# Decoder layer on one core: self-attention scores from a head's own 32 rows in place of masked queries

## The chip, the core and the metric

The kernel runs on 1 core of one Trainium2 chip. The metric is the device time of one execution in microseconds (us); lower is better. The kernel before takes 1143.13 us, the median of 3 runs.

## The reference: what is computed

A decoder layer on x of shape 8 x 256 x 128: self attention, cross attention to a context of 512 tokens, and a mixture of 8 experts, each followed by a residual sum and a layer norm. The change touches the self attention alone. It has 16 heads of 8 channels, a causal mask and float32 throughout:

```python
q = split_heads(jnp.einsum('bsd,kd->bsk', x, q_proj_weight))
k = split_heads(jnp.einsum('bsd,kd->bsk', x, k_proj_weight))
scores = jnp.einsum('bhtc,bhkc->bhtk', q, k) * scale
scores = jnp.where(causal, scores, -jnp.inf)
attn = jax.nn.softmax(scores, axis=-1)
out = jnp.einsum('bhtk,bhkc->bhtc', attn, v)
```

## The kernel before

One program for five engines: TensorE (PE), VectorE (DVE), ScalarE (ACT), GpSimd (POOL), and SyncE for transfers. The stages follow one another: self attention over 8 batches, cross attention, experts. Each engine gets its own list of steps, made by `Order`: a step has a kind, a count per batch and a due time in units of a head, and the steps of neighbouring batches interleave. Semaphores join the engines; within an engine instructions run in the order written. A bank of PSUM goes in turn to every kind of product (`banks`), and PE waits until the reader of the bank's earlier content is done.

For a batch, x is transposed (kind T) and split by ACT and DVE into a high and a low part that add up to the full value, so that PE can work in the faster float32r form on the rounded parts. Queries and keys (Q, K) are made four heads at a time (`HG`): the weights `aq_hi`, `aq_lo`, `ak_hi`, `ak_lo` hold the 8 channels of a head four times over, and three products with the parts of x give 128 rows, 32 of them for each head. ACT rounds them (L496), and DVE combines rounded and full value with a factor of 0 or -1 from `part` per row (L562, L568), so that each of the four copies is a high or a low part. The product over a head's 32 rows then gives the score to full precision.

In the 128 rows of `k_parts` and `q_parts` before, the four copies are the outer index: copy r of head j stands in rows 32 r + 8 j to 32 r + 8 j + 7. So a head's rows are scattered, and POOL writes for each head a copy of the queries in which all other heads' rows are zero (kind Q_HEAD, L458), by a multiplication with a column of `head_of`. PE multiplies that copy with all 128 rows of the keys (kind S, L653), two products of 256 columns a head, one for each half of the queries.

Behind a head's scores, DVE masks them and takes the row maximum (L578), ACT makes exponentials and sums (L506), PE transposes the probabilities (kind PT, L659, three transposes), ACT and DVE in turn copy them from PSUM (L513, L585), and PE multiplies four heads' probabilities with their values (kind PV, L677). These last products write 32 rows each: they use 128 rows by 32 columns of the array, where all others use 128 by 128. The reciprocal sums are widened on POOL (kind WIDE, L473), transposed on PE (L685) and multiplied in by DVE (L601); OUT (L692) closes the batch. POOL also splits the weights of the cross attention in pieces (kind SPLIT, L465, L467) while the self attention runs.

Due times of PE around the scores, in units of a head:

```python
"S": (SH, -0.5), "PT": (SH, 4.75), "K": (SG, -3.5), "Q": (SG, -4), "V": (1, 2),
```

Of the kernel before, what the change touches and what calls it, by code (L numbers as in the profile page):

```python
# [25 lines left out]
ALU = mybir.AluOpType  # L26
ACT = mybir.ActivationFunctionType
AX = mybir.AxisListType
F32 = mybir.dt.float32
F32R = mybir.dt.float32r  # L30
# [3 lines left out]
P = 128  # L34
# [81 lines left out]
def wait(engine, semaphore, count):  # L116

    if not isinstance(count, int) or count > 0:
        engine.wait_ge(semaphore, count)
# [189 lines left out]
def self_attention(nc, sem, sb, ps, m, mem):  # L309


    B, S, D, T, C, CT, KT = m.B, m.S, m.D, m.T, m.C, m.CT, m.KT
    SH, SD, SG, INNER = m.SH, m.SD, m.SG, m.INNER
    ident, state, gb = m.ident, m.state, m.gb
# [3 lines left out]
    HG = SH // SG  # L318
# [5 lines left out]
    def bank(s, n=BANK, at=0):  # L324
        return ps[:, s, at:at + n]
# [7 lines left out]
    wo_pad = sb(mem, "wo_pad", [P, SH, 32])  # L333
    wo_t = sb(mem, "wo_t", [P, SG, D])
    part = sb(mem, "part", [P, 2])
    head_of = sb(mem, "head_of", [P, HG])
    causal = sb(mem, "causal", [P, S])
    xt_hi = sb(mem, "xt_hi", [P, 2, S], F32R)
    xt_lo = sb(mem, "xt_lo", [P, 2, S], F32R)
    round_kq = sb(mem, "round_kq", [P, 2, S], F32R)  # L340
    k_parts = sb(mem, "k_parts", [P, SG, S], F32R)
    q_parts = sb(mem, "q_parts", [P, 2, S], F32R)
    q_head = sb(mem, "q_head", [P, 4, S], F32R)
    vals = sb(mem, "vals", [P, 2, T, SH, 32])
    masked = sb(mem, "masked", [P, MASKED, PV_COLS])
    spare = sb(mem, "spare", [P, MASKED])
# [17 lines left out]
    full = {k: sem(f"a_{k}_full") for k in ("T", "K", "Q", "V", "S", "PT", "R", "OUT")}  # L364
    xh_done, x_ready = sem("a_xh_done"), sem("a_x_ready")
    kh_done, k_ready = sem("a_kh_done"), sem("a_k_ready")
    qh_done, q_ready = sem("a_qh_done"), sem("a_q_ready")
    q_head_ready = sem("a_q_head_ready")
    v_ready = sem("a_v_ready")
    masked_ready = sem("a_masked_ready")  # L370
    exp_done = sem("a_exp_done")
# [9 lines left out]
    def taken(kind, batch, i):  # L381
# [22 lines left out]
        "EXP": (SH, 3), "PT": (SH // 2, 6.75), "K": (SG, -1.75), "Q": (SG, -3), "R": (SG, 11.25),  # L404
        "T": (1, -3.5), "TX": (1, -4), "TC": (1, -3.75)}, only=FIRST_CROSS)
    pool_order = Order(B, SH, {
        "Q_HEAD": (SH, 1.25), "WIDE": (SG, 10.75), "SPLIT": (3, 5.5, 5)})
    banks = Turns(pe_order, (*full, *FIRST_CROSS), BANKS, 4)

    x_rows = m.x.rearrange("b (j p) d -> b p j d", p=P)  # L410
# [29 lines left out]
    def gpsimd(pool, between=None):  # L440
        pool.memset(ident[:, :], 0.0).then_inc(consts, 1)
        pool.memset(causal[:, :], 0.0).then_inc(consts, 1)
        pool.memset(m.ones[:, :], 1.0).then_inc(consts, 1)
        pool.wait_ge(consts, 3)
        pool.affine_select(out=ident[:, :], in_=ident[:, :], compare_op=ALU.not_equal, fill=1.0,
                           base=0, pattern=[[-1, P]], channel_multiplier=1).then_inc(consts, 1)

        pool.affine_select(out=causal[:, P:S], in_=causal[:, P:S], compare_op=ALU.is_ge, fill=BIG,
                           base=0, pattern=[[-1, P]], channel_multiplier=1).then_inc(consts, 1)

        splits = ((m.wk_hi, m.wk_lo, raw_kv, 0), (m.wv_hi, m.wv_lo, raw_kv, INNER), (m.wq_hi, m.wq_lo, raw_q, 0))

        def emit(kind, b, par, i):
            if kind == "Q_HEAD":
                g = i // HG
                pool.wait_ge(q_ready, b * SG + g + 1)
                wait(pool, full["S"], b * SH + i - 3)
                pool.tensor_tensor(q_head[:, i % 4, :], q_parts[:, g % 2, :].bitcast(F32),  # L458
                                   head_of[:, i % HG:i % HG + 1].broadcast_to([P, S]),
                                   ALU.mult).then_inc(q_head_ready, 1)  # L460
            if kind == "SPLIT":
                hi, lo, whole, at = splits[i]
                cols, src = bass.ds(b * P, P), whole[:, bass.ds(b * P + at, P)]
                pool.wait_ge(loaded_kv, 32)
                pool.tensor_copy(hi[:, cols], src).then_inc(cross_hi, 1)  # L465
                pool.wait_ge(cross_hi, b * 3 + i + 1)
                pool.tensor_tensor(lo[:, cols], src, hi[:, cols].bitcast(F32), ALU.subtract).then_inc(cross_lo, 1)  # L467
            if kind == "WIDE":
                n = b * SG + i
                wait(pool, full["R"], n - 1)  # L470
                pool.wait_ge(rsum_ready, n + 1)
                src = rsum[:, i % 2, :, :].rearrange("p t h -> p (t h)").unsqueeze(2)
                pool.tensor_tensor(rsum_wide[:, i % 2, :, :, :].rearrange("p t h c -> p (t h) c"),  # L473
                                   m.ones[:, :].rearrange("p (a c) -> p a c", c=32),
                                   src.broadcast_to([P, T * HG, 32]), ALU.mult).then_inc(wide_ready, 1)
        pool_order.run(emit, between)
# [44 lines left out]
    def vector(dve, between=None):  # L521
        count = [0]

        def link(instruction):
            count[0] += 1
            instruction.then_inc(setup, 1)
            dve.wait_ge(setup, count[0])

        dve.memset(wo_pad[:, :, :], 0.0)
        dve.memset(vals[:, :, :, :, :], 0.0)  # L530
        link(dve.memset(part[:, :], 0.0))
        for rows, col in ((slice(32, 64), 0), (slice(96, 128), 0), (slice(64, 96), 1), (slice(96, 128), 1)):
            last = dve.memset(part[rows, col:col + 1], -1.0)
        link(last)
        dve.wait_ge(consts, 5)

        link(dve.tensor_reduce(head_of[:, :], ident[:, :].rearrange("p (q j c) -> p j q c", q=4, j=HG),
                               AX.XY, ALU.add))
        dve.wait_ge(loaded_w, 64)
        link(dve.tensor_copy(wo_pad[:, :, 0:SD], raw[:, 3, :].rearrange("p (h c) -> p h c", h=SH)))  # L540
        dve.wait_ge(wt_hi_done, 1)
# [7 lines left out]
        def emit(kind, b, par, i):  # L549
# [14 lines left out]
                                         op0=ALU.mult, op1=ALU.add).then_inc(k_ready, 1)  # L564
            if kind == "Q":
                dve.wait_ge(qh_done, b * SG + i + 1)
                wait(dve, q_head_ready, b * SH + HG * (i - 1))
                dve.scalar_tensor_tensor(out=q_parts[:, i % 2, :], in0=round_kq[:, 1, :].bitcast(F32),  # L568
                                         scalar=part[:, 1:2], in1=bank(banks.place("Q", b, i), S),
                                         op0=ALU.mult, op1=ALU.add).then_inc(q_ready, 1)  # L570
            if kind == "S":
                n, s, r = b * SH + i, banks.place("S", b, i), i % MASKED
# [8 lines left out]
            if kind == "PT":  # L581
                g, h = 2 * i // HG, 2 * i + 1
# [27 lines left out]
    def tensor(pe, cross, between=None):  # L610
        pe.wait_ge(consts, 4)
        pe.wait_ge(loaded_w, 64)
        for i in range(2):
            for r in range(4):
                nc.tensor.transpose(ps[:, i, :].rearrange("p (g r c) -> p g r c", g=SG, r=4)[:, :, r, :],
                                    raw[:, i, :], ident[:, :])
        nc.tensor.transpose(bank(2, P), raw[:, 2, :], ident[:, :]).then_inc(wt_full, 1)
        def emit(kind, b, par, i):
            if kind in full or kind in FIRST_CROSS:
                s = banks.place(kind, b, i)  # L620
# [5 lines left out]
            if kind == "T":  # L626
                pe.wait_ge(loaded_x, 16 * (b + 1))
                for j in range(T):
                    last = nc.tensor.transpose(bank(s, P, j * P), x_in[:, par, j, :], ident[:, :])
# [10 lines left out]
            if kind == "V":  # L640
                wh, wl = wv_hi[:, :], wv_lo[:, :]
                for t in range(T):
# [4 lines left out]
                    last = nc.tensor.matmul(o, xl, wh, start=False, stop=True)  # L647
                last.then_inc(full["V"], 1)
            if kind == "S":
                pe.wait_ge(k_ready, b * SG + i // HG + 1)  # L650
                pe.wait_ge(q_head_ready, b * SH + i + 1)
                for j in range(T):
                    last = nc.tensor.matmul(bank(s, S, j * S), q_head[:, i % 4, j * P:(j + 1) * P],  # L653
                                            k_parts[:, i // HG, :], start=True, stop=True)
                last.then_inc(full["S"], 1)
            if kind == "PT":
                pe.wait_ge(exp_done, T * (b * SH + i + 1))
# [9 lines left out]
            if kind == "PV":  # L667
# [6 lines left out]
                for kt, lo in ((0, 0), (1, P)):  # L674
                    for j in range(HG):
                        h = i * HG + j
# [927 lines left out]
```

## Time and profile before

| | |
|---|---|
| median of 3 runs | 1143.13 us (1143.12 to 1143.51) |
| span of the profiled execution | 1141.7 us |
| PE, share of the span | 96% |
| DVE | 77% |
| ACT | 64% |
| POOL | 47% |

The span goes from the first to the last instruction of the profiled execution; what the runs have beyond it lies before and after. Shares are means over stages with different limits. A busy PE is not a PE at its peak: the ends of matmuls are modelled, and a matmul's time includes a part that overlaps the next one, so the distance between starts tells more than a duration. "PEld" is PE's weight load, which goes on beside its products.

### The profile page before, as it was taken

The numbers are of one execution on the slowest core, as the hardware profiler recorded it, in microseconds if no ns is written. First come the engines' busy times: TensorE is split into PE (matmuls) and PEld (weight loads), VectorE is DVE, ScalarE is ACT, GpSimd is POOL, SyncE is SP. The second block draws the span as 40 slices with busy tenths as digits, with TensorE's granted clock in tenths as the row PEclk, the third lists the DMA queues.
The fourth block names the chain that finished last, engine by engine and source line by source line (L and its number), as shares of the span: only waits on it lengthen the run. The fifth ranks groups of instructions, "written<-read, shape, count | busy, mean of one in ns | idle before, by whom it ended". The sixth has DMA issues, their size and how long they took to land.

```text
span 1141.7 us, 27503 instructions
## 1 busy us (share of the span) xinstructions
PE 1099.8 (96%) x8781; PEld 946.0 (83%) x8781; DVE 881.5 (77%) x2789; ACT 735.3 (64%) x1755; POOL 538.2 (47%) x881
## 2 busy tenths in 40 slices
PE   6999988999999999999999999999999999999997
PEld 6888876788887887887888888788888887999997
DVE  7999998877787777777877878877878776655555
ACT  6999997767666766766665775665767565322221
POOL 4666774544564365446456445544644432410101
PEclk9999999999999999999999999999999999999999
DMA  2000011000000000000000000000000003000000
GB/s 93 7 7 11 7 44 37 3 11 1 1 1 11 1 1 11 1 1 11 2 1 1 11 2 1 1 1 2 1 2 1 2 1 91 8 10 6 6 11 11
DMA packets 14684, 12.39 MB, mean 11 GB/s; under 512 B 1360, under 2 KB 13648, under 8 KB 14416
## 3 DMA queue, kind: packets, MB, share of 16 engines
q1 hardware_dynamic: 14128, 10.43, 3.1%
q8 instruction: 75, 1.23, 0.5%
q14 instruction: 65, 0.53, 0.2%
q10 hardware_dynamic: 416, 0.20, 0.1%
HBM read 9.57 MB, written 1.05 MB: 9 GB/s over the span
## 4 chain that ended last, share of the span: by engine, by line
PE 63%; POOL 7%; issue 4%; ACT 1%; DVE 1%; POOLq 0%; DVEq 0%; ACTq 0%
PE ps L1163 12%; PE ps L1152 12%; PE ps L1146 11%; PE ps L1568 5%; POOL xk_parts L890 3%; PE ps L1549 3%; PE ps L1550 3%; PE ps L1551 3%; PE ps L1178 3%; PE ps L1136 2%; PE ps L1137 2%; PE ps L1138 2%; PE ps L1171 2%; PE ps L1118 2%; PE ps L1120 1%
## 5 line engine op out<-in xcount | busy, mean ns | idle before, releaser
L890 POOL TENSOR_TENSOR xk_parts<-k_raw,xk_parts 64x768 fp32r<-64x768 f32 x128 | 236.0, 1844 | 313.2 <-DVE xk_parts L1009 310.5
L1033 DVE CUSTOM_DVE_ANT_0 xmasked<-ps,bar 128x768 f32<-128x768 f32 x256 | 244.2, 954 | 4.3 <-issue 0.6
L946 ACT ACTIVATE xprobs<-xmasked,xlow 128x768 f32<-128x768 f32 x256 | 238.2, 931 | 1.3 <-DVE xlow L1033 1.0
L1146 PE MATMUL ps<-xk_parts,xq_parts 128*128 128x512 f32 (+1 forms) x1024 | 232.7, 349 | 2.8 <-ACT k_raw L926 1.5
L1152 PE MATMUL ps<-ident,xprobs 128*128 128x128 f32 x1536 | 215.1, 276 | 5.6 <-DVE xlow L1033 5.4
L1146 PEld LDWEIGHTS ps<-xk_parts,xq_parts 128*128 128x128 f32 x1024 | 173.7, 189 | 29.0 <-ACT k_raw L926 3.2
L1152 PEld LDWEIGHTS ps<-ident,xprobs 128*128 128x128 f32 x1536 | 168.8, 140 | 15.3 <-DVE xlow L1033 10.2
L1163 PE MATMUL ps<-xprobs_t,xvals 128*64 128x256 f32 x1536 | 179.9, 383 | 1.1 <-issue 1.1
L1163 PEld LDWEIGHTS ps<-xprobs_t,xvals 128*64 128x64 f32 x1536 | 104.8, 137 | 57.9 <-issue 11.9
L1038 DVE COPY xprobs_t<-ps 128x768 f32<-128x768 f32 x128 | 121.6, 950 | 2.0 <-PE ps L1152 2.0
L926 ACT ACTIVATE k_raw<-ps 128x768 f32<-128x768 f32 x64 | 52.0, 812 | 102.5 <-PE ps L1120 89.6
L1364 ACT ACTIVATE xvals<-ps 128x512 f32<-128x512 f32 x71 | 42.3, 598 | 114.0 <-PE ps L1551 112.8
L506 ACT ACTIVATE probs<-masked,low 128x128 f32<-128x128 f32 (+1 forms) x256 | 115.4, 464 | 0.0
L113 DVE MEMSET xspare<- 128x1 f32 x256 | 15.1, 59 | 128.5 <-issue 109.5
L952 ACT ACTIVATE xprobs_t<-ps 128x768 f32<-128x768 f32 x128 | 103.2, 806 | 1.5
L1476 DVE TENSOR_TENSOR xvals<-ps,xvals 128x512 f32<-128x512 f32 x71 | 49.0, 692 | 68.0 <-ACT xvals L1364 68.0
L958 ACT ACTIVATE xrsum_t<-ps 128x256 f32<-128x256 f32 x64 | 24.6, 385 | 112.5 <-PE ps L1171 112.5
L458 POOL TENSOR_TENSOR q_head<-q_parts,head_of 128x256 fp32r<-128x256 f32 x128 | 76.7, 616 | 37.5 <-DVE q_parts L568 37.5
L578 DVE CUSTOM_DVE_ANT_0 masked<-ps,causal 128x128 f32<-128x128 f32 (+1 forms) x256 | 79.3, 352 | 0.0
L938 ACT ACTIVATE xvals<-ps 128x768 f32<-128x768 f32 x64 | 52.0, 812 | 40.9 <-PE ps L1138 40.9
L1568 PE MATMUL ps<-w_down,xvals 128*128 128x128 f32 x568 | 74.7, 275 | 0.5 <-DVE xvals L1476 0.5
L1009 DVE CAST xk_parts<-k_raw 64x768 fp32r<-64x768 f32 x128 | 70.2, 548 | 1.2 <-ACT k_raw L926 1.2
(246 smaller groups left out, 2531.4 us busy)
## 6 DMA issues: line engine op xcount, KB each, us to landing
ctx_in<-in_ctx SPq DMA_DIRECT2D x8, 256.0 KB, 3.4
w_rest<-in_L_ffn_w SPq DMA_DIRECT2D x2, 768.0 KB, 5.7
raw_kv<-in_L_xattn_Wkv SPq DMA_DIRECT2D x1, 1024.0 KB, 5.3
out<-state SPq DMA_DIRECT2D x8, 128.0 KB, 1.8
x_in<-in_x SPq DMA_DIRECT2D x7, 128.0 KB, 2.1
raw_q<-in_L_xattn_Wq SPq DMA_DIRECT2D x1, 512.0 KB, 6.1
wout<-in_L_xattn_Wout SPq DMA_DIRECT2D x1, 512.0 KB, 3.9
keep_all<-in_mask_BxS_bk SPq DMA_DIRECT2D x1, 512.0 KB, 5.1
```

The costliest lines, as they stand in the source:

```text
L458: pool.tensor_tensor(q_head[:, i % 4, :], q_parts[:, g % 2, :].bitcast(F32), head_of[:, i % HG:i % HG + 1].broadcast_to([P, S]), ALU.mult) ...
L506: nc.scalar.activation(probs[:, i % 4, lo:hi], masked[:, r, lo:hi], ACT.Exp, scale=-1.0, bias=low[:, r, j:j + 1], accum_out=sums[:, g % 2, ...
L578: dve.tensor_tensor_reduce(masked[:, r, lo:hi], bank(s, hi - lo, j * S), causal[:, S - (hi - lo):S], 1.0, 3e38, ALU.add, ALU.min, low[:, r ...
L890: pool.tensor_tensor(k_parts[dst, i // 2 % 2, h, :], k_raw[src, :], k_parts[src, i // 2 % 2, h, :].bitcast(F32), ALU.subtract).then_inc(k_ ...
L946: nc.scalar.activation(probs[:, i % 4, :], masked[:, i % 4, :], ACT.Exp, scale=-1.0, bias=low[:, i % 4:i % 4 + 1], accum_out=sums[:, pair ...
L952: nc.scalar.activation(probs_t[:, i % 4, :, 0, :], slot(slots.place("PT", b, 2 * i), KEYS).rearrange("p (k t) -> p k t", k=KT), ACT.Copy). ...
L1033: dve.tensor_tensor_reduce(masked[:, i % 4, :], slot(slots.place("S", b, i), KEYS), bar[:, par, :], 1.0, 3e38, ALU.add, ALU.min, low[:, i ...
L1038: dve.tensor_copy(probs_t[:, i % 4, :, 1, :], slot(slots.place("PT", b, 2 * i + 1), KEYS).rearrange("p (k t) -> p k t", k=KT)).then_inc(pt ...
L1146: last = nc.tensor.matmul(slot(s, hi - lo, lo), q_parts[:, pair % 2, h, part, t * P:(t + 1) * P], k_parts[:, pair % 2, h, lo:hi], start=pa ...
L1152: last = nc.tensor.transpose(slot(s, P, j * P), probs[:, i % 4, j * P:(j + 1) * P], ident[:, :])
L1163: last = nc.tensor.matmul(ps[h * XD:(h + 1) * XD, O_BANK + i % 2, 0:S], vals[:, i // 2 % 2, j, c:c + XD], probs_t[:, (2 * i + h) % 4, j, : ...
L1568: last = nc.tensor.matmul(slot(s, D, j * D), hidden[:, i % 3, k * S + j * P:k * S + (j + 1) * P], w_down[:, i, k, :], start=(k == 0), stop ...
```

## The change

The weights are laid out with the head as the outer index (the transposes of the set-up write `(h r c)` in place of `(g r c)`), so that copy r of head j now stands in rows 32 j + 8 r to 32 j + 8 r + 7, and a head's 32 rows are adjacent. PE takes a head's scores as products over these 32 rows of `q_parts` and `k_parts`, and the masked copies, their tile and their semaphore are gone. `part` now changes value every 8 rows; it is made on DVE by a reduction of the identity (`picks`) and four subtractions, which wait for POOL's identity. The queries' buffer on DVE is released by finished score products.

```diff
-    head_of = sb(mem, "head_of", [P, HG])
+    picks = sb(mem, "picks", [P, 4])
...
-    q_head = sb(mem, "q_head", [P, 4, S], F32R)
...
-    q_head_ready = sem("a_q_head_ready")
...
-        "Q_HEAD": (SH, 1.25), "WIDE": (SG, 10.75), "SPLIT": (3, 5.5, 5)})
+        "WIDE": (SG, 10.75), "SPLIT": (3, 5.5, 5)})
...
-            if kind == "Q_HEAD":
-                g = i // HG
-                pool.wait_ge(q_ready, b * SG + g + 1)
-                wait(pool, full["S"], b * SH + i - 3)
-                pool.tensor_tensor(q_head[:, i % 4, :], q_parts[:, g % 2, :].bitcast(F32),
-                                   head_of[:, i % HG:i % HG + 1].broadcast_to([P, S]),
-                                   ALU.mult).then_inc(q_head_ready, 1)
...
+        dve.wait_ge(consts, 5)
+
+        quarters = ident[:, :].rearrange("p (j r c) -> p r j c", j=HG, r=4)
+        dve.tensor_reduce(picks[:, :], quarters, AX.XY, ALU.add)
         link(dve.memset(part[:, :], 0.0))
-        for rows, col in ((slice(32, 64), 0), (slice(96, 128), 0), (slice(64, 96), 1), (slice(96, 128), 1)):
-            last = dve.memset(part[rows, col:col + 1], -1.0)
-        link(last)
-        dve.wait_ge(consts, 5)
-
-        link(dve.tensor_reduce(head_of[:, :], ident[:, :].rearrange("p (q j c) -> p j q c", q=4, j=HG),
-                               AX.XY, ALU.add))
+        link(dve.tensor_tensor(part[:, 0:1], part[:, 0:1], picks[:, 1:2], ALU.subtract))
+        dve.tensor_tensor(part[:, 1:2], part[:, 1:2], picks[:, 2:3], ALU.subtract)
+        link(dve.tensor_tensor(part[:, 0:1], part[:, 0:1], picks[:, 3:4], ALU.subtract))
+        link(dve.tensor_tensor(part[:, 1:2], part[:, 1:2], picks[:, 3:4], ALU.subtract))
...
-                wait(dve, q_head_ready, b * SH + HG * (i - 1))
+                wait(dve, full["S"], b * SH + HG * (i - 1))
...
-                nc.tensor.transpose(ps[:, i, :].rearrange("p (g r c) -> p g r c", g=SG, r=4)[:, :, r, :],
+                nc.tensor.transpose(ps[:, i, :].rearrange("p (h r c) -> p h r c", h=SH, r=4)[:, :, r, :],
...
-                pe.wait_ge(q_head_ready, b * SH + i + 1)
-                for j in range(T):
-                    last = nc.tensor.matmul(bank(s, S, j * S), q_head[:, i % 4, j * P:(j + 1) * P],
-                                            k_parts[:, i // HG, :], start=True, stop=True)
+                pe.wait_ge(q_ready, b * SG + i // HG + 1)
+                own = slice(32 * (i % HG), 32 * (i % HG) + 32)
+                for j in range(T):
+                    last = nc.tensor.matmul(bank(s, S, j * S), q_parts[own, i // HG % 2, j * P:(j + 1) * P],
+                                            k_parts[own, i // HG, :], start=True, stop=True)
```

The lines of the kernel after the change lie 7 to 9 lower: L646 is the scores' line there, L652 the transposes', L670 the value products'.

On PE, in the middle of the self attention: transposes of probabilities, the scores of the next head, the value products of four heads and the next transposes. Before:

```order
L659 MATMUL ps<-ident,probs 128x128 [waits a_exp_done,a_masked_ready]
L659 MATMUL ps<-ident,probs 128x128 x2
L653 MATMUL ps<-k_parts,q_head 128x256 [waits a_q_head_ready,a_k_ready,a_pt_dve]
L653 MATMUL ps<-k_parts,q_head 128x256
L677 MATMUL ps<-probs_t,vals 32x256 [waits a_v_ready,a_pt_dve,a_heads_ready,a_pt_act,a_weights]
L677 MATMUL ps<-probs_t,vals 32x256 x3
L677 MATMUL ps<-probs_t,vals 32x128 x4
L659 MATMUL ps<-ident,probs 128x128 [waits a_exp_done,a_q_ready]
```

And now:

```order
L652 MATMUL ps<-ident,probs 128x128 [waits a_exp_done,a_masked_ready]
L652 MATMUL ps<-ident,probs 128x128 x2
L646 MATMUL ps<-k_parts,q_parts 128x256 [waits a_q_ready,a_k_ready,a_pt_dve]
L646 MATMUL ps<-k_parts,q_parts 128x256
L670 MATMUL ps<-probs_t,vals 32x256 [waits a_v_ready,a_pt_dve,a_heads_ready,a_pt_act,a_weights]
L670 MATMUL ps<-probs_t,vals 32x256 x3
L670 MATMUL ps<-probs_t,vals 32x128 x4
L652 MATMUL ps<-ident,probs 128x128 [waits a_exp_done,a_q_ready]
```

The order is the same; the scores read `q_parts` and wait for it, and no longer for POOL's copy. Their width is shown as that of the output; that they now take 32 rows of the operands is in the diff.

On POOL, from one piece of the cross weights to the next, in the second batch. Before:

```order
L465 CAST wv_hi<-raw_kv 128x128
L467 TENSOR_TENSOR wv_lo<-raw_kv,wv_hi 128x128
L473 TENSOR_TENSOR rsum_wide<-ones,rsum 128x256
L458 TENSOR_TENSOR q_head<-q_parts,head_of 128x256 x4
L473 TENSOR_TENSOR rsum_wide<-ones,rsum 128x256
L458 TENSOR_TENSOR q_head<-q_parts,head_of 128x256
L465 CAST wq_hi<-raw_q 128x128
L467 TENSOR_TENSOR wq_lo<-raw_q,wq_hi 128x128
L458 TENSOR_TENSOR q_head<-q_parts,head_of 128x256 x3
L473 TENSOR_TENSOR rsum_wide<-ones,rsum 128x256
```

And now:

```order
L456 CAST wv_hi<-raw_kv 128x128
L458 TENSOR_TENSOR wv_lo<-raw_kv,wv_hi 128x128
L464 TENSOR_TENSOR rsum_wide<-ones,rsum 128x256 x2
L456 CAST wq_hi<-raw_q 128x128
L458 TENSOR_TENSOR wq_lo<-raw_q,wq_hi 128x128
L464 TENSOR_TENSOR rsum_wide<-ones,rsum 128x256
```

All copies of the queries are gone from between the splits and the widened reciprocals, whose order stays.

## Rows read from the trace of the kernel before

**Rows 1.** The page, parts 1 and 2: engines, and 40 slices.

```profile
PE 1099.8 (96%) x8781; PEld 946.0 (83%) x8781; DVE 881.5 (77%) x2789; ACT 735.3 (64%) x1755; POOL 538.2 (47%) x881
...
ACT  6999997767666766766665775665767565322221
...
PEclk9999999999999999999999999999999999999999
```

**Rows 2.** Table of windows: batches 3, 6, 7, 8, busy time by engine.

```profile
core 0: us, PE busy (x) PEld busy (x) DVE busy (x) ACT busy (x) POOL busy (x), PEclk, DMA share, GB/s
...
47.32:68.54 21.22, 20.23 (x202) 17.58 (x200) 19.48 (x108) 20.86 (x87) 13.89 (x27) 1.00 0.03 7
...
111.00:132.67 21.67, 20.12 (x199) 17.26 (x198) 20.38 (x114) 20.98 (x87) 14.08 (x28) 1.00 0.04 9
...
132.67:154.96 22.29, 21.16 (x205) 17.87 (x203) 20.47 (x113) 20.95 (x86) 17.61 (x46) 1.00 0.08 24
...
154.96:180.00 25.04, 21.61 (x205) 18.00 (x204) 21.94 (x115) 22.20 (x89) 16.98 (x36) 1.00 0.09 29
```

**Rows 3.** Waits, first 260 us; then batches 3 and 4.

```profile
PE ps L653 <- POOL q_head L458: 2.0, 3, 1.1
...
POOL q_head L458 <- DVE q_parts L568: 8.0, 8, 1.5
...
PE ps L637 <- DVE xt_lo L557: 1.6, 2, 0.8
```

**Rows 4.** Timeline (start, length, engine, line): scores between transposes.

```profile
94.06 0.49 PE L659 MATMUL ps<-ident,probs 128*128 128x128 f32 x3
...
94.30 0.48 PE L653 MATMUL ps<-k_parts,q_head 128*128 128x256 f32 x2
...
94.52 0.35 PEld L659 LDWEIGHTS ps<-ident,probs 128*128 128x128 f32 x3
...
94.63 0.49 PE L659 MATMUL ps<-ident,probs 128*128 128x128 f32 x3
```

**Rows 5.** Timeline: scores before and transposes after value products.

```profile
96.33 0.47 PE L653 MATMUL ps<-k_parts,q_head 128*128 128x256 f32 x2
...
96.73 0.59 PEld L677 LDWEIGHTS ps<-probs_t,vals 128*32 128x32 f32 x16
...
96.73 0.86 PE L677 MATMUL ps<-probs_t,vals 128*32 128x256 f32 x16
...
97.52 0.31 PEld L659 LDWEIGHTS ps<-ident,probs 128*128 128x128 f32 x3 [0.20 <-issue]
...
97.52 0.55 PE L659 MATMUL ps<-ident,probs 128*128 128x128 f32 x3
```

**Rows 6.** Timeline, PE: three query products after a wait.

```profile
90.74 0.36 PE L637 MATMUL ps<-xt_hi,aq_hi 128*128 128x256 f32 x1 [0.81 <-DVE xt_lo L557]
...
90.94 0.28 PE L638 MATMUL ps<-xt_lo,aq_hi 128*128 128x256 f32 x1
...
91.05 0.28 PE L639 MATMUL ps<-xt_hi,aq_lo 128*128 128x256 f32 x1
```

**Rows 7.** Timeline, PE: 16 output products and the scores behind them.

```profile
172.82 2.02 PE L692 MATMUL ps<-wo_t,heads_t 128*128 128x128 f32 x16
...
174.60 0.48 PE L653 MATMUL ps<-k_parts,q_head 128*128 128x256 f32 x2
```

**Rows 8.** The page, part 5: the masked copies.

```profile
L458 POOL TENSOR_TENSOR q_head<-q_parts,head_of 128x256 fp32r<-128x256 f32 x128 | 76.7, 616 | 37.5 <-DVE q_parts L568 37.5
```

**Rows 9.** Timeline at the start: keys on DVE, the first scores.

```profile
11.39 0.48 DVE L562 SCALAR_TENSOR_TENSOR k_parts<-round_kq,part,ps 128x256 fp32r<-128x256 f32 x1 [0.16 <-ACT round_kq L496]
...
12.07 0.77 PE L653 MATMUL ps<-k_parts,q_head 128*128 128x256 f32 x2 [1.14 <-POOL q_head L458]
```

**Rows 10.** Timeline at the start: DVE's reduction, and its wait for ACT.

```profile
3.97 0.28 DVE L537 TENSOR_REDUCE head_of<-ident 128x4 f32<-128x128 f32 x1
...
7.35 0.69 DVE L542 SCALAR_TENSOR_TENSOR aq_lo<-ps,aq_hi 128x512 fp32r<-128x512 f32 x1 [2.70 <-ACT aq_hi L482]
```

## The prediction

> **What bounds the kernel now.** I read the page first: the 40 slices. Over the whole span TensorE (PE) is the busiest engine with 96%, but ScalarE (ACT) stands at 9 in slices 2 to 6, falls to 7 and lower from slice 7 on, and these slices are the self attention, the first 190 us or so; only there does the change touch anything [rows 1]. Then the table of windows, cut at the start of each batch (each cast of a batch's transposed tokens on ACT). A batch of 16 heads takes 21.22 us in the middle of the stage, with ACT busy for 20.86, PE for 20.23, DVE for 19.48 and POOL for 13.89 [rows 2]. So ACT is the bound there, with 0.36 us a batch to spare; PE comes close behind, and POOL, which the change relieves, is far from it. The chain of waits doesn't reach back into this stage, so it has to be read from windows, waits and the timeline.
>
> How much room PE has matters most. The window gives 21.22 - 20.23 = 1.0 us a batch. Since ends of matmuls are modelled and overlap the next one, I count a second time by starts. Three transposes and the two score products of a head repeat every 94.63 - 94.06 = 0.57 us without a gap [rows 4]. A product of 256 columns follows the one before after 0.11 to 0.12 us [rows 6], an output product after (174.60 - 172.82) / 16 = 0.11 us [rows 7], and the products of probabilities with values hold PE for 97.52 - 96.73 = 0.79 us [rows 5]. Per batch: 16 x 0.57 = 9.1; 24 key and query products x 0.115 = 2.8; 4 x (0.79 + 0.07 before it, see below) = 3.4; 8 + 2 more transposes x 0.11 = 1.1; 6 value products = 0.7; 16 output products = 1.8. Sum 18.9 us, with the slower first transposes after the value products 19.1. So PE has between 1.0 and 2.1 us of room a batch; 0.8 of it is one wait for the low part of the tokens [rows 3].
>
> **The change part by part.** *POOL.* 128 masked copies of 616 ns go, 76.7 us of POOL time [rows 8]. None of it is on the path in the middle of the stage: POOL waits for DVE there (8.0 us in two batches), and over the first 260 us PE's scores waited for a masked copy three times, 2.0 us in all [rows 3]. The first of the three gains next to nothing, as the keys of the group come just as late: k_parts ends at 11.39 + 0.48 = 11.87, the product starts at 12.07 [rows 9]. I credit 0.6 us for the other two. What remains on POOL (the reciprocal rows, the splits of the cross weights) waits for DVE as before.
>
> *The new wait of the queries on DVE* counts finished score products in place of masked copies. In DVE's own order the masking of the last head that it counts comes before it and has waited for that head's scores, so the count is always there: nothing.
>
> *The set-up on DVE.* Four memsets and a reduction become one memset, a reduction of the same size and four small subtractions on one column, linked one after the other, under half a us more. DVE afterwards stands idle for 2.70 us until ACT has cast the first weights [rows 10]; that hides it.
>
> *PE.* Order and count of the instructions stay. What changes is the form of 256 score products: 32 rows by 128 columns of the array where it was 128 by 128. No row of before has a product of fewer than 128 rows, so I take its own 0.115 us as unchanged. The price is in the change of form. PE changes form today only around the value products, which use 128 rows by 32 columns. There I see three things. Between a pair of score products and what follows, 94.63 - 94.30 = 0.33 us pass when a transpose of the full form follows, and 96.73 - 96.33 = 0.40 us when the narrow form follows: 0.07 us. The weights of the full form are loaded 0.11 us ahead of their product (94.52 against 94.63); across a change of form the load starts with the product, at 96.73 and again at 97.52, having stood idle for 0.20 us before the second [rows 4, 5]. And a load that isn't ahead costs: after a wait the first product of three takes 90.94 - 90.74 = 0.20 us in place of 0.11, so 0.09 us [rows 6]; three transposes take 0.55 in place of 0.49, 0.06 us [rows 4, 5].
>
> So going into the scores costs 0.07 + 0.09 = 0.16 us, and coming out of them 0.20 - 0.11 + 0.06 = 0.15 us, if a change of rows behaves as the change of columns does. In the order every head's scores stand alone between full-form work. A batch has 16 entries; of its 16 exits 4 lead into the value products, which pay for a change of form already. 16 x 0.16 + 12 x 0.15 = 4.4 us of PE a batch. Bounds: nothing, if the array doesn't mind; and with the whole 0.20 + 0.06 at each exit and 0.20 + 0.09 at each entry 16 x 0.29 + 12 x 0.26 = 7.8 us. I take 4.4, the value straight from the nearest rows.
>
> The Trainium skill, TensorEngine Tiling (Array Packing), section Key Properties, says that changing the tiling mode, not merely the tile, drains TensorE, and lists 32 by 128 as a mode of its own. The rows above agree for columns; no run here shows it for rows. By that rule the 4.4 us stand, without it the term is nothing.
>
> *The sum.* With 4.4 us more PE needs 18.9 to 19.1 + 4.4 = 23.5 us a batch by starts, or 20.23 + 4.4 = 24.6 by busy time. ACT's 20.86 is no longer the bound; PE is. Against 21.22 that is +2.3 to +3.4 us; the wait for the low part of the tokens may stay in part. I take +2.9. Four batches like that: 11.6. The first batch has its scores from 12.07 on and is shorter: +2. Batch 6 takes 21.67 and has PE idle for 1.55: +2.4. Batch 7 takes 22.29, with other work mixed in: +1.8. Batch 8 takes 25.04 and has 3.4 us of PE idle [rows 2], which takes up most of it: +1. That is 18.8, less 0.6 from POOL: +18.2 us. The span is 1141.7 us; the median of the runs is 1143.13, so 1.4 us lie outside the span. 1141.7 + 18.2 + 1.4 = 1161.3; I say 1161.5. The cross attention and the experts keep their code and only start later.
>
> **The rivals.** *The array changes row groups for free (the other side).* Then PE keeps 1.0 to 2.1 us of room, ACT stays the bound, and only POOL's waits go: 0 to 2 us less, near 1142. It decides from 2.1 / 28 = 0.07 us for each change of form downward. For it: PE can hold the next weights while a product runs, and nothing here shows a drain for rows. Against it: the loads at 96.73 and 97.52, which no semaphore held. Even then the gain stays small, as ACT has 0.36 us a batch to give: over four plain batches and the two disturbed ones at most 3 us, to 1140.
>
> *Half the price.* Only the late load is paid, or only the wait, some 0.08 us each way: 28 x 0.08 = 2.2 us a batch, PE at 21.3, level with today's batch. With little slack on three engines I put +0.7 us a batch, +5 in all: 1148.
>
> *The clock falls.* The granted clock is 1.00 in all rows, the level of 2.4 GHz. With a quarter of the array at work in the scores and more gaps it might drop to 1.2 GHz. The first pair of scores, right after PE's long waits at the start, takes 0.77 us in place of 0.48 [rows 4, 9]. At that pace PE would need 23.5 x 0.77 / 0.48 = 38 us a batch, 130 us more over eight batches: about 1270. Against it: PE stays occupied for most of the time either way.
>
> *More than I count.* The exits and entries at the upper bound, 7.8 us a batch, give +6 a batch and about 1183.
>
> **How the numbers follow.** The forecast as worked out, 1152 to 1175: 0.60. Half the price, 1145.5 to 1152: 0.12. Free: 0.20, of which 0.06 under 1140.8 and 0.14 within 0.2% (2.3 us, what a measurement of this kernel can tell from no change). Upper bound or clock, over 1175: 0.08. Slower by more than 0.2%: 0.60 + 0.12 + 0.08 = 0.80, same 0.14, faster 0.06. The likeliest case's own range is 1152 to 1175. The whole range goes from 1142, in the middle of the free case, to 1176; it leaves out about 0.1 below and 0.07 above.
>
> **What would show it.** Right: in a middle batch the window is 23 to 25 us long, ACT's busy time unchanged near 20.9 and now with idle time that ends on PE; the weight load of the scores starts with its product and not 0.1 us ahead; idle time of the loads at the transposes after scores, as it is now only after the value products. Wrong: batches of 21.2 us with loads of scores still running ahead, or score products whose own spacing is not 0.115 us, or a granted clock under 1.00. POOL's busy time should fall by 77 us in every case.

## The result, and the profile after

The changed kernel takes 1181.1 us, the median of 5 runs, against 1143.13 us before: the ratio is 1.0311, with a 95% interval of 1.0269 to 1.0353. It is slower, as forecast, but by 38 us where the forecast said 18.4. The runs don't agree with one another: one took 1168.39 us, the four others 1180.90 to 1182.31, where the runs before lay within 0.44 us. The profile that came with the result is of the run at 1168.39; its span is 1166.6 us, 24.9 more than before.

The windows of that profile, cut at the batches as in [rows 2] (columns as there): the first batch, one from the middle, batch 7, and the end of batch 8.

```profile
core 0: us, PE busy (x) PEld busy (x) DVE busy (x) ACT busy (x) POOL busy (x), PEclk, DMA share, GB/s
7.55:30.22 22.67, 20.15 (x100) 15.24 (x101) 15.22 (x79) 13.65 (x55) 2.68 (x7) 1.00 0.20 70
54.69:79.18 24.49, 24.35 (x201) 18.08 (x202) 20.53 (x108) 21.34 (x87) 4.54 (x12) 1.00 0.02 6
152.60:177.06 24.46, 24.32 (x201) 18.05 (x202) 21.13 (x113) 21.38 (x86) 10.46 (x35) 1.00 0.10 30
...
204.00:212.00 8.00, 7.83 (x57) 5.07 (x55) 4.03 (x21) 6.21 (x26) 2.43 (x2) 0.57 0.01 3
```

A middle batch went from 21.22 to 24.49 us. PE is busy for 24.35 of them and waits for nobody: the view of waits has no row for PE in batches 3 and 4. ACT has 21.34 us of work and now idles. POOL fell from 13.89 to 4.54 us, to no effect. Two things show besides: the first batch is 4.4 us longer (18.30 before, from the starts of the casts at 7.78 and 26.08), and near the end of the stage the granted clock is 0.57, where before it was 1.00.

The timeline of the same profile, PE and its weight loads, answers to [rows 4, 5]:

```profile
104.94 0.28 PE L631 MATMUL ps<-xt_hi,aq_lo 128*128 128x256 f32 x1
...
105.14 0.29 PEld L646 LDWEIGHTS ps<-k_parts,q_parts 32*128 32x128 f32 x2
105.14 0.50 PE L646 MATMUL ps<-k_parts,q_parts 32*128 32x256 f32 x2
...
105.57 0.19 PEld L629 LDWEIGHTS ps<-xt_hi,ak_hi 128*128 128x128 f32 x1
105.57 0.38 PE L629 MATMUL ps<-xt_hi,ak_hi 128*128 128x256 f32 x1
...
105.79 0.28 PE L630 MATMUL ps<-xt_lo,ak_hi 128*128 128x256 f32 x1
...
105.91 0.28 PE L631 MATMUL ps<-xt_hi,ak_lo 128*128 128x256 f32 x1
```

The scores are now of the form 32*128. Their weight load starts together with the product, at 105.14, and so does the next load at 105.57; before, the load behind the scores ran 0.11 us ahead [rows 4], and that of the scores ran 0.03 us ahead where they follow transposes and about 0.11 us where they follow query and key products. The product before the scores is followed after 0.20 us in place of 0.11 to 0.12. The two products and the way out of them take 105.57 - 105.14 = 0.43 us, against 0.33 in [rows 4]. Where transposes and scores alternate:

```profile
182.18 0.55 PE L652 MATMUL ps<-ident,probs 128*128 128x128 f32 x3
182.66 0.49 PE L646 MATMUL ps<-k_parts,q_parts 32*128 32x256 f32 x2
183.08 0.55 PE L652 MATMUL ps<-ident,probs 128*128 128x128 f32 x3
```

One head's round takes 183.08 - 182.18 = 0.90 us; it was 0.57. The change of form costs 0.33 us a head, where the prediction had 0.16 + 0.15 = 0.31.

The two score products themselves now start 0.50 - 0.28 = 0.22 us apart, taking the second as 0.28 us long. That is not a price of the 32 rows: of the three full-form products behind them the second also starts 0.22 us after the first (105.57, 105.79) and the third 0.12 after that, and in [rows 4], behind transposes, the full-form scores started 0.48 - 0.28 = 0.20 us apart. The long step goes with a first load that is hardly ahead of its product, if at all.

### The profile page after: what moved, and what is told of

Its sections match the earlier page's. It is cut to its first block, busy times and chain, and to the rows that moved or that the text cites. A ratio compares the mean times of both kernels' runs of the same rounds, so it can differ in the third digit from the quotient of the medians.

```text
span 1166.6 us, 27250 instructions
## 1 busy us (share of the span) xinstructions
PE 1135.9 (97%) x8781; PEld 953.2 (82%) x8781; DVE 887.7 (76%) x2789; ACT 739.1 (63%) x1755; POOL 463.6 (40%) x753
## 4 chain that ended last, share of the span: by engine, by line
PE 62%; POOL 7%; issue 4%; ACT 1%; DVE 1%; POOLq 0%; DVEq 0%; ACTq 0%
PE ps L1156 12%; PE ps L1145 11%; PE ps L1139 11%; PE ps L1561 5%; POOL xk_parts L883 3%; PE ps L1542 3%; PE ps L1543 3%; PE ps L1544 2%; PE ps L1171 2%; PE ps L1129 2%; PE ps L1130 2%; PE ps L1131 2%; PE ps L1164 2%; PE ps L1111 2%; PE ps L1113 1%
## 5 line engine op out<-in xcount | busy, mean ns | idle before, releaser
L951 ACT ACTIVATE xrsum_t<-ps 128x256 f32<-128x256 f32 x64 | 24.6, 385 | 112.4 <-PE ps L1164 112.4
L464 POOL TENSOR_TENSOR rsum_wide<-ones,rsum 128x256 f32<-128x256 f32 x32 | 19.7, 616 | 152.1 <-DVE rsum L586 152.1
```

## Experiments

Two questions: is the change of form the price of the middle batches, and where do the 7 to 21 us beyond the forecast come from, with runs that differ by up to 13.9 us among themselves?

### The changed kernel again

No edit.

> The changed kernel once more, to see why its profiled run took 1168.4 us and four others 1181. Theory A (clock at the start): a run of 1181 us has the lower level of TensorE's clock (matmuls of 256 columns 0.41 us long, in place of 0.28) some 25 us longer at the start, as half of that is the 12.7 us; its middle batches take 24.5 us as in the first profile. Rival B: the price of a change of form itself varies from run to run; then the start is alike and the middle batches are 1.5 us longer each, near 26 us.

Measured: 1179.49 us, four runs from 1168.68 to 1181.23; ratio 1.0294 (1.0237 to 1.0350). The profiled run is one of the longer ones, with a span of 1176.0 us. Its windows of the first three batches:

```profile
7.82:35.40 27.58, 25.06 (x100) 18.49 (x100) 16.12 (x80) 14.18 (x54) 3.36 (x8) 1.00 0.16 54
35.40:66.52 31.12, 31.12 (x201) 22.66 (x202) 20.96 (x106) 22.02 (x85) 3.79 (x8) 1.00 0.02 6
66.52:91.00 24.48, 24.34 (x201) 18.08 (x202) 20.54 (x108) 21.34 (x88) 4.55 (x12) 1.00 0.02 6
```

and its timeline of PE in the second batch:

```profile
39.79 0.79 PE L646 MATMUL ps<-k_parts,q_parts 32*128 32x256 f32 x2
40.51 1.51 PE L670 MATMUL ps<-probs_t,vals 128*32 128x256 f32 x16
41.95 0.90 PE L652 MATMUL ps<-ident,probs 128*128 128x128 f32 x3
```

From batch 3 to batch 7 all is as in the first profile, 24.48 us. But the second batch takes 31.12 us, and PE's products there last 0.79, 1.51 and 0.90 us, where at full speed they take 0.50, 0.86 and 0.55 [rows 5 and the rows above]. That is the lower level of the clock, 1.2 GHz: in the run with extra products below, scores that last 0.79 us stand beside a granted clock of 0.50 on record. Here the column of the granted clock reads 1.00 all the same, as it has nothing on record ahead of the first change of level; there the length of the products has to be read. The clock rises at 51.3 us in this run, at 23.5 us in the first profile, and at 16.9 us in the kernel before. From the first cast to the end of batch 2 the two runs of the changed kernel differ by (66.52 - 7.82) - (54.69 - 7.55) = 11.6 us. Theory A holds; the price of a change of form is the same in both runs.

### Scores over all 128 rows

```diff
-                own = slice(32 * (i % HG), 32 * (i % HG) + 32)
+                own = slice(0, P)
```

> The changed kernel with the scores taken over all 128 rows of queries and keys in place of a head's 32; this leaves out the separation of the heads, so a score is the sum over four heads. No masked copies, the new layout, but no change of form. Theory A (the price is the change of form): middle batches back at 21.2 us, ACT the bound, the time 1141 to 1144 us, with the clock rising at the start as in the kernel before. Rival B (the price comes with the other parts of the change, the layout, the direct wait for the queries, the idle POOL): at least 1160 us.

Measured: 1142.24 us, ratio 0.9990 (0.9981 to 0.9999), ten runs within 1.1 us. A middle batch:

```profile
47.49:68.71 21.22, 20.23 (x202) 17.56 (x200) 19.48 (x108) 20.86 (x88) 4.54 (x12) 1.00 0.03 8
```

This is the row of [rows 2] for batch 3 again, to the last digit for ACT, DVE and PE; only POOL differs. So everything else in the change, the layout, the set-up, the direct wait, POOL's 77 us, is worth about 1 us in all (1143.51 for the kernel before, measured beside it). The clock rose at 17.3 us. Theory A; what is left of the change, the form, carries its whole cost, the late rise of the clock included.

### Warming the clock

```diff
         pe.wait_ge(consts, 4)
+        warm(6)
...
+            if (kind, b, i) == ("Q", 0, 0):
+                warm(5)
+            if (kind, b, i) == ("S", 0, 0):
+                warm(2)
```

where `warm(n)` issues n products of the identity with `ones` into a free bank.

> The changed kernel with 13 more matmuls of constants on TensorE where it waits in the first 12 us (6 while the weights arrive, 5 ahead of the first queries, 2 ahead of the first scores), results unused. Theory A (late clock at the start): the clock rises early in all runs, all runs agree, and the time is 1155 to 1165 us, with middle batches of 24.5 us as before. Rival B (the runs at 1181 have their time from the middle batches): still two levels, about 1168 and 1181.

Measured: 1177.78 us, 1167.55 to 1180.06; ratio 1.0283 (1.0237 to 1.0329). Neither theory as it stands: the runs spread as rival B has it, but the middle batches are not longer, and the clock did rise early, at 6.1 us, and fell again.

```profile
9.04:16.40 7.36, 6.88 (x40) 5.11 (x39) 5.31 (x25) 3.33 (x13) 1.44 (x4) 1.00 0.40 131
16.40:33.19 16.79, 16.79 (x72) 11.95 (x71) 10.40 (x56) 10.67 (x42) 1.93 (x4) 0.50 0.01 2
33.19:64.94 31.75, 31.75 (x201) 23.28 (x202) 20.96 (x106) 22.01 (x85) 3.79 (x8) 0.73 0.02 6
64.94:89.44 24.50, 24.36 (x201) 18.09 (x202) 20.54 (x108) 21.33 (x88) 4.56 (x12) 1.00 0.02 6
...
16.93 0.79 PE L654 MATMUL ps<-k_parts,q_parts 32*128 32x256 f32 x2
```

The last line is of the timeline (L654 is the scores' line in this kernel).

From 16.4 us, with the scores of the first batch under way, the granted clock is 0.50, the level of 1.2 GHz, into batch 2, up to 50.5 us. From the first scores at 12.55 us to the fall the profile shows no idle time of PE, and in the 34.1 us at the lower level none either. So no idle time of PE right before it brought this clock down, and none held it there.

### The first batch in the full form

```diff
-                own = slice(32 * (i % HG), 32 * (i % HG) + 32)
+                own = slice(0, P) if b == 0 else slice(32 * (i % HG), 32 * (i % HG) + 32)
```

> The changed kernel with the scores of the first of the eight batches over all 128 rows, and of the other seven over a head's 32; in the first batch this leaves out the separation of the heads. Theory A (32-row scores at the start are what keeps TensorE's clock at its lower level): the clock rises near 17 us as in the kernel before, the runs agree with one another, the first batch takes 18.3 us, batches 2 to 7 take 24.5 us, the time is 1160 to 1164 us. Rival B (the clock stays unsettled wherever such scores run): runs still spread over 10 us, and the clock falls again in batch 2.

Measured: 1160.92 us, four runs from 1160.65 to 1161.22; ratio 1.0153 (1.0138 to 1.0168).

```profile
7.72:25.89 18.17, 14.82 (x104) 13.39 (x104) 14.72 (x79) 13.03 (x54) 2.49 (x6) 1.00 0.25 86
25.89:49.48 23.59, 22.75 (x198) 17.44 (x197) 20.24 (x108) 21.10 (x87) 4.66 (x12) 1.00 0.03 8
49.48:73.98 24.50, 24.36 (x201) 18.09 (x202) 20.54 (x108) 21.31 (x88) 4.54 (x12) 1.00 0.02 6
```

The clock rises at 16.1 us and stays up; the first batch takes 18.17 us, and the runs agree within 0.6 us. Against the median of the changed kernel, full-form scores in one batch of eight are worth 20 us, while the price of the form in the other seven stays. Theory A holds in all its numbers but one: batch 2 takes 23.59 us, not 24.5. The costs are now apart: 1160.9 - 1143.15 = 17.8 us for the form in seven batches, with the clock up from 16.1 us on; and 7 to 21 us, by run, for the form in the first batch with all that the clock does then.

### Scores over 64 rows

```diff
-                own = slice(32 * (i % HG), 32 * (i % HG) + 32)
+                own = slice(64 * (i % HG // 2), 64 * (i % HG // 2) + 64)
```

> The changed kernel with scores over 64 rows of queries and keys in place of 32; this leaves out the separation of the heads two by two. Theory A (the price is the change of form, whatever its rows): middle batches of 24.5 us, waits of 0.20 us between transposes and scores as with 32 rows. Rival B (the price grows with what is left out of the array): middle batches nearer to 21.2 us, 22 to 23.5. In both, if half of the array at work is enough, the clock rises earlier than with 32 rows and the runs agree better.

Measured: 1168.53 us, 1166.52 to 1177.85; ratio 1.0236 (1.0193 to 1.0278). A middle batch takes 24.54 us, and the two products with the way out take 92.73 - 92.30 = 0.43 us as with 32 rows:

```profile
92.30 0.50 PE L646 MATMUL ps<-k_parts,q_parts 64*128 64x256 f32 x2
92.73 0.38 PE L629 MATMUL ps<-xt_hi,ak_hi 128*128 128x256 f32 x1
```

Theory A: the price is that of changing the form, the same with 64 rows as with 32. The clock didn't settle better; in the profiled run it rose at 51.0 us.

### Two heads at a time

```diff
-                at = first + i * (step[0] if step else units / count)
+                at = first + (i - i % 2 if kind in paired else i) * (step[0] if step else units / count)
```

with `paired=("S",)` for PE's order.

> The changed kernel with the scores of two heads directly one after the other on TensorE (the odd head one step earlier), so that there are half as many changes of form, and two row groups side by side. Theory A (each change of form costs about 0.17 us of TensorE): 2.5 us a batch less by half the changes, and less again if two heads run at the same time, so TensorE needs 20 to 22 us a batch and ACT is the bound again: batches of 21.2 to 22 us, 1143 to 1155 us. Rival B (the price is in each 32-row product itself, as they now follow one another after 0.22 us in place of 0.115): 16 x 2 products unchanged, batches of 23.5 us or more, over 1158 us.

Measured: 1187.45 us, ratio 1.0384 (1.0369 to 1.0400): slower still. The middle batch and the waits of two batches (total, times, longest):

```profile
83.12:110.01 26.89, 22.14 (x200) 17.01 (x200) 20.41 (x108) 21.33 (x87) 4.54 (x12) 1.00 0.02 7
...
PE ps L646 <- DVE low L570: 6.6, 12, 0.8
```

PE's busy time fell from 24.35 to 22.14 us, as theory A has it, but a new wait took more than that back: the second head's scores need a bank that DVE has yet to mask. Theory A is right on the work and wrong on the time; the time and the batch are in rival B's range, but not for its reason, as the work did fall. So the masking was paired too:

```diff
-        "V": (1, 1.75)})
+        "V": (1, 1.75)}, paired=("S",))
...
-    MASKED = 4
+    MASKED = 8
```

> The pairs of scores again, with the masking on DVE in the same pairs and eight places for masked scores in place of four, so that TensorE need not wait for DVE to give back the banks. Theory A (half as many changes of form): TensorE's waits for DVE fall below 1 us a batch, TensorE needs about 22 us, batches of 21.5 to 23 us, 1145 to 1158 us. Rival B (in pairs TensorE always runs into the banks): batches stay over 24.5 us.

Measured: 1148.51 us, ratio 1.0044 (1.0028 to 1.0061). The middle batch takes 21.69 us, PE 20.73, ACT 20.89: theory A. PE's timeline:

```profile
54.21 0.49 PE L652 MATMUL ps<-ident,probs 128*128 128x128 f32 x3
54.63 0.50 PE L646 MATMUL ps<-k_parts,q_parts 32*128 32x256 f32 x4
55.06 0.55 PE L652 MATMUL ps<-ident,probs 128*128 128x128 f32 x3
```

Four products, of two heads, take 0.43 us: what two take alone. The Trainium skill has this in TensorE: Matmul & The Clock Gate, section Part 3: Packing small matmuls — row/col tiling: matmuls in different row groups run at the same time. The trace agrees, with these 0.43 us for four products. Half as many changes of form and two heads side by side bring the middle batches back from 24.5 to 21.7 us. The clock also rises earlier than with single heads, at 20.6 us, and the first batch takes 20.8 us. Together that is 32 of the 38 us; no run parts the two.

### Four heads at a time

The pairing of scores and masking and the eight places stay; the 2 becomes a 4:

```diff
-                at = first + (i - i % 2 if kind in paired else i) * (step[0] if step else units / count)
+                at = first + (i - i % 4 if kind in paired else i) * (step[0] if step else units / count)
```

> Scores of all four heads of a group one after the other on TensorE, and their masking in the same fours on DVE, eight places for masked scores. Theory A (TensorE pays by the change of form, and heads in different row groups run side by side): a quarter of the changes of form, eight products starting within about 0.25 us of each other; TensorE needs 18 to 20 us a batch and ACT bounds it, if the banks allow: batches of 21.2 to 22 us, 1142 to 1150 us. Rival B (four banks at once are too many of six): TensorE waits for DVE by several us a batch, batches over 23 us.

Measured: 1167.16 us, ratio 1.0207 (1.0189 to 1.0226). At best eight products take hardly longer than two, 0.45 us:

```profile
64.14 0.52 PE L646 MATMUL ps<-k_parts,q_parts 32*128 32x256 f32 x8
64.59 0.55 PE L652 MATMUL ps<-ident,probs 128*128 128x128 f32 x3
...
67.83 0.86 PE L670 MATMUL ps<-probs_t,vals 128*32 128x256 f32 x16 [1.21 <-ACT probs_t L504]
```

but PE, with some 19.2 us of work in 24, now stands before the value products and waits for copies of the probabilities. Theory A on PE's work; batches of 24.4 to 24.6 us as rival B has them, but the wait shown is for ACT's copies and not for DVE. The same with the scores and their masking one head later:

```diff
-        "S": (SH, -0.5), "PT": (SH, 4.75), "K": (SG, -3.5), "Q": (SG, -4), "V": (1, 2),
+        "S": (SH, 0.5), "PT": (SH, 4.75), "K": (SG, -3.5), "Q": (SG, -4), "V": (1, 2),
...
-        "S": (SH, -0.5), "K": (SG, -3.5), "Q": (SG, -4.25), "PT": (SH // 2, 5.5),
+        "S": (SH, 0.5), "K": (SG, -3.5), "Q": (SG, -4.25), "PT": (SH // 2, 5.5),
```

> As the fours, but with the scores and their masking due one head later. Theory A as for the fours: if TensorE's waits for the banks were what the fours lack, they are shorter here, as the scores are made less far ahead; 1142 to 1150 us. Rival B: ACT now waits for the masking of the last of four, batches longer than with the fours above.

Measured: 1160.0 us, ratio 1.0149 (1.0133 to 1.0166), middle batches of 23.5 us. Better than the fours above, but neither theory's numbers.

### A version that beats both?

The same three calls of `warm`, 13 matmuls, in the kernel before:

```diff
+        warm(6)
...
+                warm(5)
...
+                warm(2)
```

> The kernel before with the 13 more matmuls of constants in the first 12 us. Theory A (the lower clock at the start costs the kernel before something too): the clock rises before 10 us in place of 17 and the scores and queries of the first batch run at full speed; 1 to 3 us less, 1140 to 1142 us. Rival B (ACT and the chain of first steps bound the first batch, not TensorE): within 0.2% of 1143.5 us.

Measured: 1143.33 us, ratio 1.0000 (0.9991 to 1.0010). The clock rose at 6.9 us, and the first batch took 16.84 us in place of 18.30; but it began at 9.43 in place of 7.78, since the extra products stand ahead of the first transposes. The gain and its price cancel. Rival B by its number, for another reason. With full-form scores the clock, once up, stayed up through the stage.

The pairs masked in pairs, with the same three calls added:

> The pairs masked in pairs with the 13 more matmuls of constants in the first 12 us. Theory A (pairs fill TensorE well enough that a clock once raised stays up): the clock rises before 10 us and stays, the first batch takes 1 to 2.5 us less than in the pairs without them, 1145.5 to 1148 us. Rival B (32-row scores in the first batch let it fall again, as they did singly): the clock falls near 16 us and the time is 1148 us or more.

Measured: 1145.54 us, ratio 1.0022 (1.0012 to 1.0031). The clock rises at 5.3 us and stays up until 172.6, where single heads with the same extra products lost it at 16.4; the first batch takes 17.0 us. Theory A. And with two due times moved:

```diff
-        "XLO": (1, -5.25), "RECIP": (SG, 5.75), "NORM": (SG, 10), "OUT": (1, 23.5),
+        "XLO": (1, -5.25), "RECIP": (SG, 5.75), "NORM": (SG, 10.5), "OUT": (1, 23.5),
...
-        "EXP": (SH, 3), "PT": (SH // 2, 6.75), "K": (SG, -1.75), "Q": (SG, -3), "R": (SG, 11.25),
+        "EXP": (SH, 3), "PT": (SH // 2, 6.75), "K": (SG, -1.75), "Q": (SG, -3), "R": (SG, 11.75),
```

> The pairs with the 13 matmuls at the start, and two due times moved: ACT's copy of the transposed reciprocals half a head later, DVE's normalisation with it half a head later. Theory A (in the pairs ACT, with 20.9 us of work in a batch of 21.7, loses 0.55 us a batch waiting for TensorE's transposes of the reciprocals): that wait goes, batches of 21.2 to 21.4 us, 1142 to 1144 us, level with the kernel before. Rival B (another wait for TensorE takes its place): 1145 us or more.

Measured: 1148.83 us, ratio 1.0048 (1.0035 to 1.0062). ACT's wait for the transposed reciprocals is still there, 1.1 us in two batches, and the batches are still 21.7 us, so the edit didn't do what it was meant to, and the theory behind it stays untested; the time is in rival B's range, but no other wait took that one's place. The profiled run had two stretches at the lower clock near the end of the stage. No kernel here that keeps the heads apart in its scores beats the one before.

## Why the prediction missed

*What bounds before.* Right that POOL does not: the kernel with full-form scores, with 9 us a batch less on POOL, takes 21.22 us a batch all the same. That it is ACT rather than PE rests on its 20.86 us of work against 20.23; no run changed ACT alone.

*The change of form.* Right in kind and nearly in size: 0.33 us a head for 0.31, a middle batch +3.27 us for +2.9, batch 7 +2.2 (24.46 - 22.29) for +1.8. The reading of columns for rows held: over batches 3 to 6 of the first profile each of the 64 entries takes 0.20 to 0.21 us and each exit as much, and at all of them the load starts with its product, as the part on what would show it asked. One of its signs of being wrong came too, score products that are not 0.115 us apart. They are 0.22 us apart, but so are the first two full-form products behind them, so that belongs to the late load, which the sum had priced; behind transposes they were 0.20 us apart before the change too [rows 4]. In size a middle batch came out near the upper of the two counts (24.49 us against 23.5 by starts and 24.6 by busy time), 0.37 us above what the sum took. The rule on tiling modes (the Trainium skill, TensorEngine Tiling (Array Packing), Key Properties) agrees with the trace on rows too: 0.20 us from the product before to the scores.

*POOL, the queries' wait, the set-up.* Nothing to speak of, as said: the kernel with full-form scores has all three and is about 1 us faster than before, for the 0.6 us credited. The first cast of the tokens starts at 7.55 and 7.82 us in the two profiles, where it was 7.78, so the set-up delays nothing to speak of.

*The first batch, and the clock in it.* This is the step that failed. The sum has +2 us for the first batch, at the clock of the kernel before, and the full clock for batch 2. The first batch came out at +4.4 us in the better profile and at 27.58 - 18.30 = +9.3 in the other, which lost 31.12 - 24.48 = 6.6 us more in batch 2. In that run the span is 34.3 us longer where the sum had 18.2, and batches 1 and 2 make up 14.3 of the 16.1 us between. The prediction knew the lower clock at the start [rows 9], but took its end, which no row of before dates, as fixed. The run with full-form scores in the first batch shows that the single narrow scores there delay the rise: without them the clock rises at 16.1 us and the batch takes 18.17. No run has single narrow scores in the first batch at the full clock, so the +2 itself stays unmeasured.

*The clock as a rival* was there, but as a case of all or nothing: a stage at 1.2 GHz throughout, about 1270 us. What happened lies between: the low level lasts to 23.5 or 51.3 us in the two profiles and then gives way. The argument against the rival, that PE stays occupied, did not hold: PE was busy for 31.12 us of the 31.12 in batch 2 at the low level. It needed a price in microseconds for each batch at that level, 6.6, and a look at which products run while the clock is still low.

*The end of the stage.* The 25.04 us of [rows 2] are not a batch: no ninth cast marks its end, 180.00 is a cut by hand. +1 for batch 8 missed a second stretch at the lower level, 204 to 211 us in the first profile: from its start of batch 8 on, that run lost 2.8 us, the other, without such a stretch, 0.3. All profiles with pairs or fours have one or two such stretches, of 3.4 or 6.8 us, between 151 and 216 us; none with full-form scores in all batches has one.

*The range* ended at 1176, since the upper case was given 0.08. The median is near the 1183 of the rival with the exits and entries at their upper bound, but that is luck: it has +6 us a batch, and a middle batch measured +3.27. With the first batch in the full form the time is 1160.92, and the forecast was 1161.5: that near, but also by chance: that kernel doesn't pay for the form in the first batch, where the sum had +2, pays 0.55 us less than forecast in batch 2 and 0.7 less from batch 8 on, and 0.3 to 0.4 us more in each of batches 3 to 7.

*Left open:* what it is about lone narrow scores that keeps the clock low, what decides whether it rises at 23 or at 51 us in one and the same kernel, and what brings the stretch near the end. No profile is of a run at 1181 us. That such a run pays both the late rise and that stretch (1168.4 + 11.6 = 1180) is argued: the granted clock on record fits, 0.996 in five of the six runs from 1180.9 us up as in the first profile, against 0.999 in the run at 1177.8 without the stretch; but the longest, at 1182.31, has 0.999 and doesn't fit.

## What to carry to other kernels

Count how often PE changes the form of its products, not how many products have fewer rows: here a lone pair of 32-row products among full ones costs 0.33 us, one of 64 rows the same way out (0.43 us) and as long a batch, and the products of four heads, sent together, hardly more than those of one. Here narrow products came near the old time only in packs, with banks and readers that can follow; and POOL's masked copies were nearly free, as doing without them saves about 1 us. And where the first products run at the lower clock, ask of a change whether it delays the rise: here that and the form in the first batch came to 7 to 21 us, by run, beside 17.8 us for the form in the seven others.

## What the hardware showed beyond that

- With single heads' scores in a narrow form the clock, once up at 6.1 us, fell again at 16.4 us, though PE had no idle time on record from 12.55 us on, and it rose again at 50.5 us; 64 rows didn't help (51.0 us). With full-form scores in the first batch it rose at 16.1 us and stayed, even as the narrow form followed in the other seven. With narrow scores in pairs it rose at 20.6 us, and with the extra products at 5.3 us, and stayed up through batch 7 (174.2 and 172.6 us).
- Eight 32-row products of four heads take 0.45 us from the first start to the next transposes, two of one head 0.43 us; the first products of two heads start within 0.01 us of each other.
